# A graph attention layer in two stages: source terms from a table for every second pair of edge blocks, rings of eight blocks, and a normalisation moved from VectorE to ScalarE

## The chip, the cores and the metric

The kernel runs on one core of a Trainium2 chip. Its time is the device time of that core in microseconds (us); smaller is better. Everything is computed in float32.

## The reference, cut to what matters

50,000 nodes have 768 features each, seen as 12 heads of 64. 25,000 edges go from `src` to `dst`; `dst` is sorted. Nodes without an incoming edge get an empty sum.

```
ft  = einsum('nhd,ed->nhe', x, W_fc)          # per head
a1  = sum(ft * attn_l, -1)                    # source term,      [n, 12]
a2  = sum(ft * attn_r, -1)                    # destination term, [n, 12]
e   = leaky_relu(a1[src] + a2[dst], 0.2)
ee  = exp(e - segment_max(e, dst)[dst])
alpha = ee / segment_sum(ee, dst)[dst]
agg = segment_sum(alpha[:, :, None] * ft[src], dst)
res = einsum('nhd,ed->nhe', x, W_res)
out = layernorm(x + relu(res + agg))          # over 768 features, eps 1e-5
```

## The kernel before

The kernel has two stages with a barrier between them, and a short set-up ahead of both (lines 77 to 136), which transposes the weights, lays them out as block diagonal matrices and turns the attention vectors into `u_att`.

**The node stage** (lines 139 to 348) writes layernorm(x + relu(res)) for all nodes, as if no node had an edge. It works in 196 groups of 256 rows; a group is loaded as one transfer, each of the 128 partitions holding two rows, and is worked off as two halves of 128 rows. Per half, TensorE turns six 128x128 pieces of `xin` (line 241), ScalarE copies them out of PSUM to `xT` (266), TensorE multiplies each with the block diagonal `w_res` (230), VectorE adds relu of that to `xin` and sums the row (283), GpSimd makes the negative mean (341), ScalarE squares (258), GpSimd makes variance and rstd per group (331, 334), and VectorE normalises two groups later (318). SyncE issues one load (205) and one store (201) per group; six groups are in flight. The loop repeats six groups as one lap.

**The edge stage** (lines 354 to 901) recomputes the nodes that have edges, in 201 blocks of 128 edges: 196 of level 0, four of level 1 and one of level 2. A node whose edges lie across blocks is closed by the higher levels, whose inputs are the first and the last partial sum of each block below. Two blocks make a pair; the pairs of level 0 number 98. For each block GpSimd gathers the source rows `xs` and the destination rows `xd` from `x` (536) and at the end scatters the finished rows to the output (557). TensorE turns `xd` (592) and `xs` (600), each in six pieces, through one PSUM region, `turned`, which ScalarE copies to `xdT` (713) and `xsT` (719). The scores of a pair are matrix products of `xdT` and of `xsT` with `u_att` (632). VectorE forms the running maxima with two scans (812, 816), ScalarE the exponential (745), and TensorE turns the weights (661, 663), sums the denominators (670), sums the weighted source rows `y` by node (582) and projects (616 with `w_res`, 623 with `w_agg`). VectorE adds up (769), ScalarE squares (729), VectorE makes the variance (864), GpSimd rstd (566). Then VectorE normalises the first block of a pair (874) and ScalarE the second (757), for which VectorE makes the shift -mean*rstd (871).

What sets the order: each engine runs its own list of steps, one step per pair, written out by hand, and waits on semaphores. In a step, `now` is the pair that is projected, `soon` the next one, `later` the one after, `before` the one ahead of `now`; GpSimd gathers for the pair three steps ahead and scatters for the pair two steps back. An engine never passes over an instruction that waits. Buffers are rings of six blocks (three pairs). TensorE's list is unrolled over the whole stage; the others loop over three pairs.

## Time and profile before

| | |
|---|---|
| three timed runs | median 2038.17 us (2031.27 to 2042.53) |
| profiled execution | 2044.51 us, of which the span from first to last instruction is 2042.7 us |
| TensorE clock granted over the span | 0.986 |
| busy share of the span | PE 95%, PEld 90%, DVE 71%, ACT 72%, POOL 55% |
| node stage | about 10 to 807 us |
| edge stage | about 811 us to the end |

The profile page cuts the span into 40 slices. The first fifteen or so are the node stage, the others the edge stage:

```profile
PE   6999999999999996899999999999999999999995
DVE  5777777777777776476676666676676667766773
ACT  5888888888888886466666666666666666666663
POOL 2444444444444444466666665676676656666662
DMA  6999999999999997556666666676676667767751
```

Each digit is the busy share of one slice in tenths, 9 being 90% or more. PE is TensorE's matmul side and PEld its weight loads, DVE is VectorE, ACT ScalarE, POOL GpSimd and SP SyncE. A float32 matmul stands in the trace as two records, a transpose as one. Every engine but TensorE has idle slices in both stages, and idle time of an engine that nothing waits for costs nothing.

### The profile page before, as it was taken

The numbers are of one execution on the slowest core, as the hardware profiler recorded it, in microseconds if no ns is written. First come the engines' busy times: TensorE is split into PE (matmuls) and PEld (weight loads), VectorE is DVE, ScalarE is ACT, GpSimd is POOL, SyncE is SP. The second block draws the span as 40 slices with busy tenths as digits, with TensorE's granted clock in tenths as the row PEclk, the third lists the DMA queues.
The fourth block names the chain that finished last, engine by engine and source line by source line (L and its number), as shares of the span: only waits on it lengthen the run. The fifth ranks groups of instructions, "written<-read, shape, count | busy, mean of one in ns | idle before, by whom it ended". The sixth has DMA issues, their size and how long they took to land. (4 is left out here: it accounts for less than half of the span.)

```text
span 2042.7 us, 96677 instructions
## 1 busy us (share of the span) xinstructions
PE 1934.0 (95%) x36512; PEld 1835.8 (90%) x36512; DVE 1444.0 (71%) x4233; ACT 1476.6 (72%) x2383; POOL 1119.7 (55%) x1500
## 2 busy tenths in 40 slices
PE   6999999999999996899999999999999999999995
PEld 6999999999999996788888888898898888888894
DVE  5777777777777776476676666676676667766773
ACT  5888888888888886466666666666666666666663
POOL 2444444444444444466666665676676656666662
PEclk9999999999999998899999999999999999999998
DMA  6999999999999997556666666676676667767751
GB/s 245 389 394 395 392 395 394 396 394 392 394 396 390 397 395 292 167 158 170 174 188 183 194 188 188 192 206 189 197 214 199 200 189 207 210 195 211 213 163 46
DMA packets 138548, 535.71 MB, mean 262 GB/s; under 512 B 23449, under 2 KB 51771, under 8 KB 138290
## 3 DMA queue, kind: packets, MB, share of 16 engines
q1 hardware_dynamic: 90290, 323.01, 42.8%
q0 software_dynamic: 48000, 208.62, 32.9%
q8 instruction: 241, 3.95, 0.8%
q14 instruction: 17, 0.14, 0.0%
HBM read 325.37 MB, written 232.78 MB: 273 GB/s over the span
## 5 line engine op out<-in xcount | busy, mean ns | idle before, releaser
L230 PE MATMUL psum<-w_res,xT 128*128 128x128 f32 x4704 | 590.2, 275 | 2.1 <-DVE res L283 2.0
L230 PEld LDWEIGHTS psum<-w_res,xT 128*128 128x128 f32 x4704 | 557.0, 192 | 2.6 <-issue 2.2
L283 DVE SCALAR_TENSOR_TENSOR res<-psum,xin 128x768 f32<-128x768 f32 x392 | 375.4, 958 | 180.5 <-PE psum L230 180.5
L258 ACT ACTIVATE junk<-res,negmean 128x768 f32<-128x768 f32 x392 | 367.3, 937 | 90.1 <-POOL negmean L341 89.9
L341 POOL TENSOR_SCALAR negmean<-part 128x1 f32<-128x1 f32 x392 | 184.1, 470 | 412.0 <-DVE res L283 412.0
L536 POOL DMA_INDIRECT xd<-in_x_dram,idx x201 | 239.1, 1190 | 294.1 <-DVE res L769 257.0
L241 PE MATMUL psum<-ident,xin 128*128 128x128 f32 x2352 | 322.0, 273 | 8.6 <-DMA xin<-in_x_dram 8.6
L769 DVE SCALAR_TENSOR_TENSOR res<-psum,xd 128x384 f32<-128x384 f32 x402 | 208.2, 555 | 166.5 <-PE psum L623 165.7
L582 PE MATMUL psum<-same,y 128*128 128x128 f32 x2412 | 311.5, 279 | 7.9 <-issue 4.7
L266 ACT COPY xT<-psum 128x768 f32<-128x768 f32 x392 | 311.8, 795 | 9.1 <-PE psum L241 8.0
L582 PEld LDWEIGHTS psum<-same,y 128*128 128x128 f32 x2412 | 290.6, 195 | 9.3 <-issue 5.8
L708 ACT COPY aggT<-psum 128x768 f32<-128x768 f32 x201 | 160.8, 800 | 165.5 <-PE psum L582 164.8
L241 PEld LDWEIGHTS psum<-ident,xin 128*128 128x128 f32 x2352 | 271.5, 142 | 8.7 <-DMA xin<-in_x_dram 8.7
L536 POOL DMA_INDIRECT xs<-in_x_dram,idx x196 | 237.7, 1213 | 70.2 <-issue 47.6
L719 ACT COPY xsT<-psum 128x768 f32<-128x768 f32 x196 | 156.7, 799 | 159.8 <-PE psum L600 154.7
L318 DVE TENSOR_SCALAR res<-res,negmean,rstd 128x768 f32<-128x768 f32 x392 | 265.1, 677 | 2.0 <-POOL rstd L334 2.0
L557 POOL DMA_INDIRECT out_dram<-res,out_idx x201 | 208.6, 1038 | 75.2 <-issue 64.4
L623 PE MATMUL psum<-w_agg,aggT 64*64 64x64 f32 x9648 | 208.6, 221 | 30.7 <-issue 30.1
L623 PEld LDWEIGHTS psum<-w_agg,aggT 64*64 64x64 f32 x9648 | 183.5, 135 | 36.3 <-issue 34.3
L713 ACT COPY xdT<-psum 128x768 f32<-128x768 f32 x201 | 159.6, 794 | 72.9 <-PE psum L592 72.9
L793 DVE TENSOR_TENSOR y<-xs,alpha 128x768 f32<-128x768 f32 x201 | 192.4, 957 | 22.0 <-issue 10.7
L592 PE MATMUL psum<-ident,xd 128*128 128x128 f32 x1206 | 175.0, 282 | 20.7 <-DMA xd<-in_x_dram,idx 19.6
(88 smaller groups left out, 2583.6 us busy)
## 6 DMA issues: line engine op xcount, KB each, us to landing
xin<-in_x_dram SPq DMA_DIRECT2D x196, 768.0 KB, 7.4
out_dram<-res SPq DMA_DIRECT2D x195, 768.0 KB, 6.0
dst_row<-in_dst_rows_dram SPq DMA_DIRECT2D x100, 128.0 KB
apart<-apart_rows SPq DMA_DIRECT2D x402, 3.0 KB
xd<-in_x_dram,idx POOLq DMA_INDIRECT x201, 4.4
out_dram<-res,out_idx POOLq DMA_INDIRECT x201, 3.9
passed_terms<-wmd SPq DMA_DIRECT2D x200, 0.2 KB
xs<-in_x_dram,idx POOLq DMA_INDIRECT x196
```

Source lines behind the costliest of these rows:

```text
L230: last = nc.tensor.matmul(ps[:, c * P:(c + 1) * P], xT[:, t % 2, c * P:(c + 1) * P], w_res[:], start=True, stop=True)
L241: last = nc.tensor.transpose(xT_ps(t)[:, c * P:(c + 1) * P], xin[:, s, j, c * P:(c + 1) * P], ident[:])
L258: nc.scalar.activation(junk[:, j, :], res[:, s, j, :], ACT.Square, bias=negmean[:, s, j, :], accum_out=ssq[:, s, j, :]).then_inc(ssq_ready, 1)
L266: nc.scalar.copy(xT[:, t % 2, :], xT_ps(t)).then_inc(xT_copied, 1)
L283: nc.vector.scalar_tensor_tensor(out=res[:, s, j, :], in0=proj_ps(t), scalar=0.0, in1=xin[:, s, j, :], op0=ALU.max, op1=ALU.add, accum_out ...
L318: nc.vector.tensor_scalar(res[:, s, j, :], res[:, s, j, :], negmean[:, s, j, :], rstd[:, s, j, :], ALU.add, ALU.mult).then_inc(out_ready, 1)
L536: nc.gpsimd.indirect_dma_start(out=dest, out_offset=None, in_=x, in_offset=bass.IndirectOffsetOnAxis(ap=idx[:, e.s, k:k + 1], axis=0), bou ...
L557: nc.gpsimd.indirect_dma_start(out=out, out_offset=bass.IndirectOffsetOnAxis(ap=out_idx[:, e.s:e.s + 1], axis=0), in_=res2[:, e.s, :], in_ ...
L582: last = nc.tensor.matmul(zT[:, c * P:(c + 1) * P], y[:, b.i, c * P:(c + 1) * P], same[:, b.s, :], start=True, stop=True)
L623: last = nc.tensor.matmul(proj[to, i, c, :], aggT[at, b.i, c * P + D * j:c * P + D * j + D], w_agg[at, at], start=False, stop=(c == C - 1))
L769: last = nc.vector.scalar_tensor_tensor(out=res2[:, b.s, :].rearrange("p (c i e) -> p i c e", c=C, i=2)[:, i], in0=proj[:, i], scalar=0.0, ...
L793: nc.vector.tensor_tensor(y[:, b.i, :].rearrange("p (h d) -> p h d", d=D), xs[:, b.s, :].rearrange("p (h d) -> p h d", d=D), alpha[:, b.s ...
```

## The change

Three things are changed together.

First, the node stage now also computes the source term a1 of every node. The weight of the projection, `w_node`, has 130 columns per piece in place of 128; the two more columns give the terms of the piece's two heads. VectorE copies the 12 terms of a row out of PSUM into `terms` and, as the projection now lies in two PSUM banks with gaps, makes its sum in two instructions of 384 columns. SyncE stores `terms` of each group to a table in DRAM, 96 bytes per partition, behind the store of the rows.

Second, in the edge stage the rings hold eight blocks, four pairs to a lap, and the first and third pair of a lap are looked up: their source terms are gathered from the table (12 floats per edge) and brought into the scores by a product with the identity, and `xs` is neither turned nor copied nor multiplied with `u_att` for them. `xs` itself is still gathered, since the weighted sum needs it. GpSimd's step is put in another order.

Third, both blocks of a pair are normalised on ScalarE; VectorE makes the shift for both in one instruction.

The diff, cut to its core:

```
@@ set-up @@
+                nc.gpsimd.memset(w_node[:], 0.0).then_inc(s_const, 1)
+                for c in range(C):
+                    nc.vector.tensor_copy(w_node[0:D, c, 0:D], res_fc[0:D, :]).then_inc(s_wset, 1)
+                    nc.vector.tensor_copy(w_node[D:P, c, D:2 * D], fc_res[D:P, :]).then_inc(s_wset, 1)
...
+                        nc.vector.tensor_copy(w_node[half_rows, c, 2 * D + i:2 * D + i + 1], ups[half_rows, h:h + 1]
+                                              ).then_inc(s_uc, 1)
@@ node stage @@
+                        sp.dma_start(dram_rows(table, lap, s, H)[p0:P], terms[p0:P, s]).then_inc(stored[s], 16)
...
+                        wait(pe, terms_used, 2 * S * lap + t - 1)
-                            last = nc.tensor.matmul(ps[:, c * P:(c + 1) * P], xT[:, t % 2, c * P:(c + 1) * P],
-                                                    w_res[:], start=True, stop=True)
+                            last = nc.tensor.matmul(ps[:, c // 3, c % 3, :], xT[:, t % 2, c * P:(c + 1) * P],
+                                                    w_node[:, c, :], start=True, stop=True)
...
-                            nc.vector.scalar_tensor_tensor(
-                                out=res[:, s, j, :], in0=proj_ps(t), scalar=0.0, in1=xin[:, s, j, :],
-                                op0=ALU.max, op1=ALU.add, accum_out=part[:, s, j, :]).then_inc(proj_used, 1)
+                            nc.vector.tensor_copy(terms[:, s, j, :].rearrange("p (b c w) -> p b c w", b=2, c=3),
+                                                  ps[:, :, :, 2 * D:PAIR]).then_inc(terms_used, 1)
+                            for b in range(2):
+                                cut = slice(b * (F // 2), (b + 1) * (F // 2))
+                                last = nc.vector.scalar_tensor_tensor(
+                                    out=res[:, s, j, cut].rearrange("p (c w) -> p c w", c=3),
+                                    in0=ps[:, b, :, 0:2 * D], scalar=0.0, ...
@@ edge stage @@
-            R = 6
+            R = 8
...
+                    self.looked_up = self.level == 0 and self.k % 2 == 0
... GpSimd's step
-                        if (b := pair(2)) and b.w > 1:
-                            take_dst(b.blks[1])
+                        if b := pair(3):
+                            hold(pool, idx_set, b.p + 1)
+                            for e in b.blks:
+                                take_dst(e)
...
-                        if b := pair(3):
-                            hold(pool, idx_set, b.p + 1)
-                            take_src(b.blks[0])
...
                         if b := pair(3):
-                            take_dst(b.blks[0])
-                            if b.w > 1:
-                                take_src(b.blks[1])
+                            for e in b.blks:
+                                take_src(e)
+                            if b.looked_up:
+                                for e in b.blks:
+                                    hold(pool, score_done, e.p - RPAIR + 1)
+                                    gather(e, edge_terms[:, e.s, 0:H], 0, terms_in, table)
... ScalarE's step
-                        if before and before.w > 1:
+                        if before:
                             act.wait_ge(shift_set, before.p + 1)
+                            for e in before.blks:
+                                nc.scalar.activation(res2[:, e.s, :], res2[:, e.s, :], ACT.Identity,
+                                                     bias=shift2[:, e.s, :], scale=rstd2[:, e.s, :] ...
... VectorE
-                        e = b.blks[0]
-                        nc.vector.tensor_scalar(res2[:, e.s, :], res2[:, e.s, :], negmean2[:, e.s, :],
-                                                rstd2[:, e.s, :], ALU.add, ALU.mult).then_inc(norm_set, 1)
```

How the change stands in the instruction lists, at the places where it matters. GpSimd's list in the edge stage, one pair of the loop, before (xd and xs are the gathers, out_dram the scatters, rstd the power; ISA and REGISTER_ALU belong to waits):

```order
L536 DMA xd<-in_x_dram,idx 128x768
L56 ISA
L557 DMA out_dram<-res,out_idx 50000x768 x2
L56 ISA x2
L536 DMA xs<-in_x_dram,idx 128x768
L56 REGISTER_ALU
L566 TENSOR_TENSOR rstd<-var,half 128x2
L536 DMA xd<-in_x_dram,idx 128x768
L56 REGISTER_ALU
L536 DMA xs<-in_x_dram,idx 128x768
```

The same engine and place now, in a step that gathers for a looked-up pair:

```order
L566 DMA xd<-in_x_dram,idx 128x768
L58 REGISTER_ALU
L566 DMA xd<-in_x_dram,idx 128x768
L589 DMA out_dram<-res,out_idx 50000x768 x2
L58 REGISTER_ALU
L595 TENSOR_TENSOR rstd<-var,half 128x2
L566 DMA xs<-in_x_dram,idx 128x768 x2
L58 REGISTER_ALU
L566 DMA edge_terms<-source_terms,idx 128x12 x2
```

Both gathers of `xd` now stand first, both of `xs` behind the power, and two gathers from the table are added; four indirect transfers still stand ahead of the power. TensorE's list in the edge stage, from a pair's scores to its turned weights, in any step before:

```order
L632 MATMUL psum<-xdT,u_att 32x128 x12
L632 MATMUL psum<-xsT,u_att 32x128 x12
L592 MATMUL psum<-ident,xd 128x128 x6
L616 MATMUL psum<-w_res,xdT 64x64 x24
L623 MATMUL psum<-w_agg,aggT 64x64 x24
L600 MATMUL psum<-ident,xs 128x128 x6
L661 MATMUL psum<-ident,weightT 128x102
L663 MATMUL psum<-ident,top 128x102
```

The same stretch now, in a step whose `later` pair is looked up; in the other kind of step the second row is four small products of `edge_terms` instead, and the transposes of `xs` are there:

```order
L667 MATMUL psum<-xdT,u_att 32x128 x12
L667 MATMUL psum<-xsT,u_att 32x128 x12
L625 MATMUL psum<-ident,xd 128x128 x6
L651 MATMUL psum<-w_res,xdT 64x64 x24
L658 MATMUL psum<-w_agg,aggT 64x64 x24
L697 MATMUL psum<-ident,weightT 128x102
L699 MATMUL psum<-ident,top 128x102
```

The transposes of `xs` that stood between the projection and the turned weights are gone from this step (and once more at its end).

## Rows read from the trace of the kernel before

**Rows 1.** Windows: stretch, length, busy PE PEld DVE ACT POOL, clock, DMA share, GB/s

```profile
16.00:18.00 2.00, 2.00 (x12) 1.99 (x11) 0.00 (x0) 1.47 (x2) 0.00 (x0) 1.00 1.04 433
200.00:600.00 400.00, 400.00 (x3611) 400.00 (x3610) 312.95 (x603) 354.88 (x603) 181.90 (x401) 1.00 1.01 394
900.00:1900.00 1000.00, 958.73 (x24813) 879.27 (x24812) 692.34 (x2534) 655.11 (x1011) 643.94 (x592) 1.00 0.66 194
```

**Rows 2.** Waits of PE, 900 to 1900 us: total us, times, longest us

```profile
PE psum L623 <- issue: 28.5, 38, 2.3
```

**Rows 3.** Timeline of the node stage: start us, us, what, [idle before <-releaser]

```profile
399.83 0.80 ACT L266 COPY xT<-psum 128x768 f32<-128x768 f32 x1
401.17 0.96 DVE L283 SCALAR_TENSOR_TENSOR res<-psum,xin 128x768 f32<-128x768 f32 x1 [0.43 <-PE psum L230]
401.63 1.50 PE L230 MATMUL psum<-w_res,xT 128*128 128x128 f32 x12
402.06 0.68 DVE L318 TENSOR_SCALAR res<-res,negmean,rstd 128x768 f32<-128x768 f32 x1
```

**Rows 4.** Waits of SyncE and the DMA queue, 200 to 600 us

```profile
SPq L57 <- DVE res L318: 269.2, 100, 2.7
q1 hardware_dynamic: 28850, 157.56, 100.6%
```

**Rows 5.** The same DMA queue, 1000 to 1800 us: packets, MB, share

```profile
q1 hardware_dynamic: 22387, 9.71, 7.3%
```

**Rows 6.** Timeline of the set-up

```profile
6.34 0.23 DVE L128 COPY w_res<-psum 64x64 f32<-64x64 f32 x1
6.60 3.06 DVE L135 COPY u_att<-psum 64x1 f32<-64x1 f32 x24
9.95 3.01 SPq L205 DMA_DIRECT2D xin<-in_x_dram  x6
```

**Rows 7.** Line 661 alone, 834 to 1957 us: durations, first and last start

```profile
L661 PE MATMUL psum<-ident,weightT x96: 252/253/376, 834.6 to 1956.3; 102*128 102x102 f32 x96
```

**Rows 8.** Timeline of TensorE in the edge stage

```profile
1300.62 0.84 PE L632 MATMUL psum<-xsT,u_att 128*32 128x128 f32 x24
1301.39 0.88 PE L592 MATMUL psum<-ident,xd 128*128 128x128 f32 x6
...
1304.24 0.88 PE L600 MATMUL psum<-ident,xs 128*128 128x128 f32 x6
1304.95 0.25 PE L661 MATMUL psum<-ident,weightT 102*128 102x102 f32 x1
...
2001.81 0.40 PE L650 MATMUL psum<-ident,edge_terms 128*6 128x128 f32 x8
```

**Rows 9.** Groups by line, 900 to 1900 us: busy us, mean ns | idle before

```profile
L536 POOL DMA_INDIRECT xs<-in_x_dram,idx x169 | 205.7, 1217 | 51.5 <-issue 41.2 <-DVE var L864 10.4
L536 POOL DMA_INDIRECT xd<-in_x_dram,idx x168 | 201.2, 1198 | 250.6 <-DVE res L769 219.1 <-issue 21.6 <-DVE y L793 10.0
L557 POOL DMA_INDIRECT out_dram<-res,out_idx x170 | 175.6, 1033 | 51.8 <-issue 51.8
L757 ACT ACTIVATE res<-res,shift,rstd 128x768 f32<-128x768 f32 x84 | 86.8, 1034 | 0.0
L566 POOL TENSOR_TENSOR rstd<-var,half 128x2 f32<-128x2 f32 x85 | 62.1, 730 | 2.4
L871 DVE TENSOR_TENSOR shift<-negmean,rstd 128x1 f32<-128x1 f32 x85 | 13.2, 156 | 24.6 <-POOL rstd L566 23.8
```

**Rows 10.** Timeline of VectorE and TensorE in the edge stage

```profile
1304.94 0.55 DVE L769 SCALAR_TENSOR_TENSOR res<-psum,xd 128x384 f32<-128x384 f32 x1
1305.41 0.17 DVE L778 COPY passed_sums<-aggT 128x12 f32 x1
...
1320.21 0.96 DVE L793 TENSOR_TENSOR y<-xs,alpha 128x768 f32<-128x768 f32 x1
1322.68 1.50 PE L582 MATMUL psum<-same,y 128*128 128x128 f32 x12
```

More of the change, by code:

```diff
@@ L17 @@
 C = F // P
+PAIR = 2 * D + 2
 M2 = 96 + H // 2
@@ L434, in __init__ @@
                     self.p = pair.p
+                    self.looked_up = pair.looked_up
+                    self.turned = 2 * pair.half + (0 if pair.looked_up else m)
                 def pick(self):
@@ L456, in gnn_program, with reads_of_terms @@
             AHEAD, BEHIND = 4, 3
+            TURNED = 2 * (LEVELS[0] // 4)
+            assert LEVELS[0] % 4 == 0
+            def reads_of_terms(n):
+                return sum(1 for k in range(n % R, n + 1, R) if k >= LEVELS[0] or k // 2 % 2 == 0)
             def needs(level, j):
@@ L533, in take_src, with gather @@
                             gather(e, xs[:, e.s, :], 0, xs_in)
-                    def gather(e, dest, k, done):
+                    def gather(e, dest, k, done, source=x):
                         nc.gpsimd.indirect_dma_start(
-                            out=dest, out_offset=None, in_=x,
+                            out=dest, out_offset=None, in_=source,
                             in_offset=bass.IndirectOffsetOnAxis(ap=idx[:, e.s, k:k + 1], axis=0),
@@ L587, in turn_dst @@
                         pe.wait_ge(xd_in[b.s], b.uses)
[L588 removed]
+                        wait(pe, xdT_set, b.n)
+                        wait(pe, xsT_set, TURNED if b.level else b.turned)
                         if b.level:
[L590 removed]
+                            wait(pe, sums_taken, b.n - LEVELS[0])
                         for c in range(C):
@@ L641, in score_pair @@
                             score_part(b, 1, xdT, lambda e: e.s)
-                            pe.wait_ge(xsT_set, b.blks[-1].n + 1)
+                        if not b.level and not b.looked_up:
+                            pe.wait_ge(xsT_set, b.blks[-1].turned + 1)
                             last = score_part(b, 0, xsT, lambda e: e.i)
@@ L715, in take_src @@
                     def take_src(b):
+                        if b.looked_up:
+                            return
                         if not b.level:
-                            act.wait_ge(xs_turned, b.n + 1)
+                            act.wait_ge(xs_turned, b.turned + 1)
                             wait(act, score_done, b.p)
@@ L889, in step @@
                             take_weights(soon)
+                        if b := pair(4):
+                            nc.vector.tensor_copy(idx[:, b.slots, :], all_cols[:, b.pick(), :]).then_inc(idx_set, 1)
                         if before:
-                            normalise(before)
+                            shift(before)
                             nc.vector.tensor_copy(out_idx[:, before.slots], all_cols[:, before.pick(), 2]
```

57 lines of the change are left out of this document (31 added, 26 removed).

## Prediction

> **What bounds the kernel now.** I read the windows of busy time first, because the two stages have different limits. In the node stage TensorE is busy for all of 400 us and issues 3611 records in them, 110.8 ns each; 18 of these make a half of a group, 1.994 us, and the clock granted is 1.00, the 2.4 GHz level. The DMA engines stand at a share of 1.01 in the same stretch [rows 1]. So there two resources are full, and the reader should see that VectorE (313 of 400 us), ScalarE (355) and GpSimd (182) are not. That TensorE is the one that sets the pace shows in the other engines' waits: VectorE stands 0.43 us before each sum until the projection is done, while TensorE waits for nobody [rows 3]. How near the DMA is to being the bound is the question of this stage: the engines moved 433 GB/s at a share of 1.04 when only loads ran, which is 416 at a share of 1.00, against 394 now [rows 1].
>
> In the edge stage the reader should look at the idle time of TensorE and what ended it. It is busy 959 of 1000 us, and what is left is put down to "issue", mostly ahead of the projection with 28.5 us [rows 1, 2]: it waits for its own instructions, not for an engine. GpSimd is busy only 644 of 1000 us, but its own row is misleading: each indirect transfer has an idle 0.305 us of "issue" ahead of it (51.8 us over 170 scatters), which no other work can use, and its one real wait is for VectorE's sum, 219 us [rows 9]. A pair takes 11.81 us, from 95 steps between the first and the last start of line 661 [rows 7]; two pairs, the new unit, take 23.62.
>
> **Set-up.** Twelve copies of 64x64 are added at 0.26 us from start to start, and twelve of one column at 0.128 (3.06/24): 3.1 + 1.5 = 4.6 us [rows 6]. They stand on the path: the last copy ends at 9.66 and the first load of the next block goes out at 9.95. Counted in full, +4.6 us. The added memset on GpSimd runs while TensorE waits for the weights and is counted at nothing; uncovered it would be under 1 us.
>
> **Node stage, engines.** The matrix products get 130 columns in place of 128. If a record's time goes with its columns, 110.8 ns become 112.5; over 12 records and 392 halves that is +8.1 us. If the loading of weights paces them, it is nothing, since that stays at 128. I take 8.1. VectorE had 0.89 us from the start of the sum to that of the normalisation and 0.68 for the latter [rows 3]. Now it has a copy of 0.17, two sums at 0.47 each and the same 0.68 [rows 3, 10]: 1.79 of the 2.01 us of a half, so it stays hidden; if this cover were gone, each 0.1 us per half would cost 39 us. The row sums come about 0.3 us later, and with them ScalarE's square and the next copy to `xT`; that copy ended at 400.63 and its projection began at 401.63 [rows 3], so a whole microsecond covers it. The extra wait and issue on SyncE lie in 269 us of waiting out of 400 [rows 4].
>
> **Node stage, DMA.** A group now also writes 128 packets of 96 bytes, eight on each of 16 engines. The trace has no such store in a full stretch. From below, their bytes alone are 4 ns a packet at 416 GB/s over 16 engines: 0.03 us a group. From above, the short packets of the same queue in the edge stage take 41.7 ns each (7.3% of 16 x 800 us over 22387 packets) [rows 5]: 0.33 us. These average 434 bytes; without the 338 bytes that a table packet lacks, 13 ns at the same rate, 28.7 ns are left, 0.23 us a group. I take that, as it is the nearest row. The need of a group before lies between 3.78 us (394/416 of its period) and 3.99; with 0.23 added, 4.01 to 4.22, against TensorE's 4.03. I take the middle, 4.11: the DMA becomes the bound by a little, +0.12 us over 196 groups, **+24 us**, in which TensorE's 8.1 is contained. Bounds: +8 (TensorE alone) and +45 (4.22).
>
> The Trainium skill ("DMA: Bandwidth & Descriptors", Specifications) names 512 bytes as the least transfer for line rate, below which a DMA engine reads, modifies and writes. No run here shows it for stores; by that rule the second rival below comes about.
>
> **Edge stage, TensorE.** A looked-up pair loses twelve transposes, 0.71 us for six (from 1304.24 to 1304.95), and the 24 source records of the scores, 0.77 us (1300.62 to 1301.39). It gains eight short records, which take 0.40 us with their pipeline [rows 8]; inside a stream I count 0.25. Net 1.42 + 0.77 - 0.25 = 1.94 us per looked-up pair. If TensorE alone set the pace, two pairs would take 21.7 us, and 49 looked-up pairs would bring 95 us.
>
> **Edge stage, GpSimd.** Over two pairs it now issues 14 indirect transfers: 4 x 1.198 for `xd`, 4 x 1.217 for `xs`, 4 x 1.033 for the scatters, and two gathers from the table that the trace does not have; they carry as many descriptors and few bytes, so I take 1.1 each, between the scatter's and the gather's. With two powers of 0.73 and 14 times 0.305 ahead of the transfers: 4.79 + 4.87 + 4.13 + 2.20 + 1.46 + 4.27 = **21.7 us** [rows 9]. That is as much as TensorE now needs. An engine that had 219 us of slack per 1000 becomes a second bound.
>
> Two engines with equal sums but unequal steps lose to each other. GpSimd needs some 12.2 us in a step with table gathers and 9.5 in the other, TensorE 11.3 and 10.4. So GpSimd ends every second step 0.9 us late, and with it the power, on which VectorE waits before the shift (23.8 us in all now [rows 9]); behind the shift stand the shares and `y`, which TensorE needs first in its next step. `y` ended at 1321.17 and was used from 1322.68 [rows 10], 1.5 us of cover, of which a step without `xs` transposes takes 1.42. So I count most of the 0.9, 0.6 us, as lost per two pairs: 22.3 us, a gain of 1.3 over 49 double pairs, **-65 us**. Bounds: 21.7 (-95) and 23.6 (nothing).
>
> ScalarE takes over one normalisation of 1.03 us a pair and loses two copies in every second pair; it is busy 655 of 1000 us and does it at the end of its step, where it waits for the next sums [rows 1, 9]. Counted at nothing; if this cover were gone, 1 us a pair, 98 us. The larger rings loosen waits that TensorE does not show [rows 2]: nothing. At the end of the kernel and at the barrier I count +1 (a slower last normalisation, one more store to land), and for the first pairs -2, whose `xd` is gathered first.
>
> **The sum.** +4.6 + 24 - 65 - 1 = -37 us. It is made against the profiled execution, 2044.5 us, whose span is 2042.7 with 1.8 around it; that execution is 6 us above the median of the three runs, 2038.2. From the median I predict **2001 us**. Its own range, from -75 to -8 by leaning half the terms to their bounds, is 1963 to 2030.
>
> **Rivals.**
> *TensorE alone.* GpSimd's lateness is covered everywhere, and the DMA keeps pace: +4.6 + 8 - 95 - 1 = -83, 1955 us. For it: TensorE waits for no engine now, and its "issue" idle, 41 us over 85 pairs or 1.0 us per two [rows 1, 7], is slack in which GpSimd could catch up. Against it: the sum of GpSimd has nothing to spare.
> *The table store stops the node stage.* If every short packet costs twice the 41.7 ns, as one read and one write, a group needs 0.67 us more: 4.45 to 4.66, middle 4.55, +110 us, and in all +49: 2087 us, slower. It decides from 52 ns a packet on, where a group takes 4.30 and the stage eats the whole gain. For it: the DMA is full now. Against it: the nearest packets are cheaper. The rule of the skill named above would act in this way.
> *The edge stage keeps its pace.* If GpSimd's lateness reaches every step through the shift, two pairs stay near 23.6 and the added work remains: +28, 2066 us, slower. For it: VectorE already waits for the power. Against it: there is cover in every second step.
>
> **How the numbers follow.** Forecast 0.56, TensorE alone 0.16, table store 0.13, unchanged edge stage 0.15. A measurement of this kernel can tell about 0.5% (10 us) from no change. The forecast's range is faster but for its upper edge, and the two bad rivals fall within 10 us of no change when mild: faster 0.70, within 0.5% 0.12, slower 0.18. The range that holds 8 in 10 goes from most of the TensorE-alone case to the milder half of the bad ones: 1958 to 2058.
>
> **What would show it.** In the windows of the node stage: records of TensorE at 110.8 ns with a DMA share of 1.0 and a wait for `xin` if the DMA is the bound, no wait if it is not; a half at 2.01 us or at 2.06. In the edge stage: starts of the turned weights 22.3 us apart over two pairs; GpSimd's 219 us of waiting for VectorE nearly gone, VectorE's wait for the power grown several times, and a new wait of TensorE for `y`. Table gathers far from 1.1 us, or VectorE without its wait in the node stage, would prove a step wrong. A node stage over 860 us long or an edge stage as long as before would make the whole prediction wrong.

## The result, and the profile after

The changed kernel takes 2025.6 us (median of 15 runs, 2019.8 to 2034.1) against 2040.8 of the kernel before in the same sessions: a ratio of 0.993, 95% interval 0.9917 to 0.9946. It is faster by some 14 us; 37 were forecast. The profiled execution has a span of 2024.9 us against 2042.7. The windows of it that answer to [rows 1]:

```profile
200.00:600.00 400.00, 400.00 (x3603) 400.00 (x3601) 342.68 (x1201) 342.69 (x601) 188.02 (x400) 1.00 1.02 397
900.00:1900.00 1000.00, 932.52 (x24290) 844.23 (x24287) 667.47 (x2523) 681.29 (x1045) 723.65 (x698) 0.99 0.69 201
```

The waits of TensorE from 900 to 1900 us, which answer to [rows 2] (`w_agg` products now L658, turned weights L697, sums by node L614, transposes of `xs` L635):

```profile
PE psum L658 <- issue: 32.6, 32, 3.8
PE psum L697 <- ACT weightT L783: 8.1, 17, 0.6
PE psum L697 <- issue: 7.4, 17, 2.3
PE psum L614 <- issue: 6.0, 7, 1.7
PE psum L635 <- issue: 4.9, 2, 2.7
```

Ahead of the turned weights the kernel before had this alone:

```profile
PE psum L661 <- issue: 2.1, 2, 2.0
```

VectorE's wait for the power, and two groups of GpSimd in the same stretch, against [rows 9]:

```profile
DVE shift L908 <- POOL rstd L595: 12.1, 22, 1.8
```

```profile
L566 POOL DMA_INDIRECT xd<-in_x_dram,idx x175 | 194.6, 1112 | 145.3 <-DVE res L808 91.3 <-issue 52.8 <-DVE idx L925 1.2
L566 POOL DMA_INDIRECT edge_terms<-source_terms,idx x88 | 94.3, 1072 | 26.8 <-issue 25.9 <-DVE idx L925 0.9
```

The DMA queue of the node stage, 200 to 600 us, against [rows 4]:

```profile
q1 hardware_dynamic: 43255, 158.71, 101.7%
```

The node stage issues as many TensorE records as before. In the edge stage TensorE is busy less and its stops are longer: those put down to "issue", ahead of the products with `w_agg` (now L658), grew from 28.5 us in 38 pieces to 32.6 us in 32, and a new wait stands ahead of the turned weights (now L697). GpSimd still waits 91 us for VectorE's sums ahead of the `xd` gathers (219 before), so it is not a bound, and VectorE's wait for the power fell from 23.8 to 12.1. The places at which the span was cut are the first and last transposes of the node stage and the turned weights (duration min/median/max, first and last start):

```profile
L254 PE MATMUL psum<-ident,xin x2352: 272/273/474, 18.2 to 805.3; 128*128 128x128 f32 x196
L697 PE MATMUL psum<-ident,weightT x96: 252/278/379, 837.5 to 1929.9; 102*128 102x102 f32 x96
```

| part of the span, us | before | after | change | forecast |
|---|---|---|---|---|
| to the first transpose (set-up) | 14.5 | 18.2 | +3.7 | +4.6 |
| node stage, first to last transpose | 784.1 | 787.1 | +3.1 | +24 |
| to the first turned weights | 36.1 | 32.2 | -3.9 | -2 |
| 95 pair steps | 1121.6 | 1092.3 | -29.3 | -65 |
| the rest | 86.5 | 95.1 | +8.6 | +1 |
| span | 2042.7 | 2024.9 | -17.8 | -37 |

To see what became of TensorE's relief, I cut its edge stage (900 to 1900 us) into runs of matmuls on one tile and took each kind of run, by its tile and the one ahead of it, at the 10th percentile of its length: that is its "row without stops". What the runs take above it are stops inside runs, what stands ahead of them above its own 10th percentile are waits between runs. Per pair, in us:

| kernel | row without stops | inside runs | between runs | step |
|---|---|---|---|---|
| before | 10.90 | 0.82 | 0.12 | 11.86 |
| after | 10.00 | 1.11 | 0.36 | 11.48 |
| after, a second profile | 10.04 | 1.05 | 0.35 | 11.45 |

The row fell by 0.90, near the 0.97 of the forecast (1.94 in two pairs); 0.53 of it came back. If the runs are told apart by their number of matmuls too, the rows are 10.8 and 10.0, so these figures hold to about 0.1 us. Over all 95 steps the mean step fell from 11.81 to 11.50 us, a little less than in this stretch.

"Stops over 350 ns inside runs", named below, are the times from one matmul's start to the next one's in the same run, where they are longer than that, summed from 834 to 1935 us: 52 us before, 62 after and 56 in the second profile.

### The profile page after: what moved, and what is told of

The parts are those of the page before. It is cut to its first block, busy times and chain, and to the rows that moved or that the text cites. A ratio compares the mean times of both kernels' runs of the same rounds, so it can differ in the third digit from the quotient of the medians.

```text
span 2024.9 us, 95643 instructions
## 1 busy us (share of the span) xinstructions
PE 1878.4 (93%) x35140; PEld 1772.5 (88%) x35140; DVE 1453.8 (72%) x5333; ACT 1464.0 (72%) x2386; POOL 1200.5 (59%) x1599
## 4 chain that ended last, share of the span: by engine, by line
PE 49%; issue 6%; DVE 2%; ACT 1%; POOL 0%; DMA 0%; DVEq 0%; POOLq 0%; ACTq 0%
PE psum L614 13%; PE psum L658 8%; PE psum L651 8%; PE psum L625 7%; PE psum L667 5%; PE psum L635 4%; PE psum L706 2%; PE psum L697 1%; PE psum L686 1%; DVE res L808 0%; PE psum L699 0%; DMA xd<-in_x_dram,idx 0%; DVE top L855 0%; DVE y L832 0%; DVE ahead L851 0%
## 5 line engine op out<-in xcount | busy, mean ns | idle before, releaser
L243 PE MATMUL psum<-w_node,xT 128*128 128x130 f32 x4704 | 592.8, 275 | 2.2 <-DVE res L301 2.2
L243 PEld LDWEIGHTS psum<-w_node,xT 128*128 128x128 f32 x4704 | 559.0, 191 | 2.5 <-issue 2.4
L362 POOL TENSOR_SCALAR negmean<-part 128x1 f32<-128x1 f32 x392 | 202.6, 517 | 405.3 <-DVE res L301 404.2
L301 DVE SCALAR_TENSOR_TENSOR res<-psum,xin 128x384 f32<-128x384 f32 x784 | 401.4, 550 | 0.0
L614 PE MATMUL psum<-same,y 128*128 128x128 f32 x2412 | 322.2, 285 | 10.5 <-issue 6.0
L566 POOL DMA_INDIRECT xd<-in_x_dram,idx x201 | 223.0, 1109 | 174.2 <-DVE res L808 103.9
L614 PEld LDWEIGHTS psum<-same,y 128*128 128x128 f32 x2412 | 296.2, 198 | 17.2 <-issue 8.8
L658 PE MATMUL psum<-w_agg,aggT 64*64 64x64 f32 x9648 | 217.9, 222 | 35.6 <-issue 34.8
L566 POOL DMA_INDIRECT xs<-in_x_dram,idx x196 | 216.5, 1104 | 50.6 <-issue 46.7
L658 PEld LDWEIGHTS psum<-w_agg,aggT 64*64 64x64 f32 x9648 | 188.8, 135 | 45.5 <-issue 39.1
L795 ACT ACTIVATE res<-res,shift,rstd 128x768 f32<-128x768 f32 x201 | 195.9, 1026 | 2.7 <-DVE shift L908 2.7
L651 PEld LDWEIGHTS psum<-w_res,xdT 64*64 64x64 f32 x9648 | 162.4, 135 | 39.6 <-issue 38.9
```

The source lines that it names most:

```text
L243: last = nc.tensor.matmul(ps[:, c // 3, c % 3, :], xT[:, t % 2, c * P:(c + 1) * P], w_node[:, c, :], start=True, stop=True)
L301: last = nc.vector.scalar_tensor_tensor(out=res[:, s, j, cut].rearrange("p (c w) -> p c w", c=3), in0=ps[:, b, :, 0:2 * D], scalar=0.0, in ...
L566: nc.gpsimd.indirect_dma_start(out=dest, out_offset=None, in_=source, in_offset=bass.IndirectOffsetOnAxis(ap=idx[:, e.s, k:k + 1], axis=0) ...
L614: last = nc.tensor.matmul(zT[:, c * P:(c + 1) * P], y[:, b.i, c * P:(c + 1) * P], same[:, b.s, :], start=True, stop=True)
L651: last = nc.tensor.matmul(proj[to, i, c, :], xdT[at, b.s, c * P + D * j:c * P + D * j + D], w_res[at, at], start=(c == 0), stop=False)
L658: last = nc.tensor.matmul(proj[to, i, c, :], aggT[at, b.i, c * P + D * j:c * P + D * j + D], w_agg[at, at], start=False, stop=(c == C - 1))
```

## The experiments

Each is the changed kernel with one edit, unless said otherwise. Ratios are to the kernel before, timed beside it; the changed kernel, timed again among them, stood at 0.9934 (0.9912 to 0.9957).

**The look-ups alone.**

```
-                    self.looked_up = self.level == 0 and self.k % 2 == 0
+                    self.looked_up = False
... and the counts that go with it
```

> The changed kernel, but no pair takes its source terms from the table (the table is still made and stored): rings of eight, the new order of GpSimd and both normalisations on ScalarE stay. It prices the look-ups alone. Theory A (what was given back lies in TensorE's own row: the wait for the exponential that the removed transposes used to cover, and its own instruction fetch; rings, order and ScalarE cost nothing): a pair step of 11.8 us in the stretch 900 to 1900 us, as before the change, and about 2050 us in all (2025 plus the 29 us that 95 steps gained, within 6). Theory C (the ring, the order or the normalisation on ScalarE take back part of what the look-ups give): the step is over 12.0 us and the whole 2065 us or more. Theory C' (it is they that gained, not the look-ups): 2035 us or less.

2043.0 us, ratio 1.0041 (1.0021 to 1.0061). The step is 11.66 us, with 0.78 inside runs and 0.05 between. By the time it is theory A: against 0.993 the look-ups are worth 1.1%, 22 us, and all else that was changed costs 8 us together. But the step is 0.14 us shorter than theory A has it (over all 95 steps 11.66 against 11.81 before). Two profiles of one edge stage, with the second table below, differ by more (11.28 and 11.46), so whether rings, order and the normalisations on ScalarE gain a little in the step is not shown. The longer stops and the wait ahead of the turned weights come with the look-ups.

**All pairs looked up.**

```
-                    self.looked_up = self.level == 0 and self.k % 2 == 0
+                    self.looked_up = self.level == 0
... and the counts that go with it
```

> The changed kernel with every pair of the first level looked up, not every second one: TensorE loses the rest of the transposes and score products of the sources, GpSimd gains two more gathers for every second pair. Theory A (TensorE's row sets the step, GpSimd has room): TensorE loses another 0.9 us a pair on the mean and waits for the exponential in every step now (0.3 us a pair more), so a step goes from 11.5 to between 10.6 and 11.2 us, the whole to between 1940 and 2000 us; GpSimd's wait for VectorE's sums falls from 91 us but stays over 20 us in 1000. Theory B (GpSimd sets the step, as the forecast's 22.3 us for two pairs had it): two more gathers of 1.07 us for two pairs, so the step is 0.5 us longer or more, 12.0 us, and the whole 2060 us or more.

2061.5 us, ratio 1.0137 (1.0113 to 1.016), the step 11.95 us. VectorE's and TensorE's largest waits, then GpSimd's costliest group, 900 to 1900 us:

```profile
DVE shift L908 <- POOL rstd L595: 207.8, 84, 3.4
PE psum L614 <- DVE y L832: 117.4, 77, 2.5
```

```profile
L566 POOL DMA_INDIRECT edge_terms<-source_terms,idx x167 | 205.6, 1231 | 50.9 <-issue 31.1 <-DVE res L808 19.8
```

Here GpSimd is the bound, in the way the prediction described: it has no real wait left (the 19.8 us stand in 65 pieces of at most 0.3 us, as long as its usual "issue"), VectorE waits 208 us for the power and TensorE 117 us for `y`. Two pairs take 23.9 us, against 24.5 by the forecast's sum (21.7 and two more gathers of 1.1 + 0.305). So its price was near, 0.6 us too high, and theory A's claim of room was not right; but it binds at sixteen transfers in two pairs, not at the fourteen of the change, where VectorE's wait is 12 us.

**The node stage: a second table.**

```
+                        sp.dma_start(dram_rows(table2, lap, s, H)[p0:P], terms[p0:P, s]).then_inc(stored[s], 16)
... and the counts of the stores
```

> The changed kernel, but each group of nodes stores its table rows twice, into two tables. It doubles the suspected cost of the stores in the node stage. Theory A (the DMA engines hold 128 more packets of 96 bytes a group without the stage getting longer, TensorE's row sets it): the node stage stays within 4 us of 787 us. Theory D (the forecast's: the stage is as long as its packets take, 29 ns each over 16 engines): 128 packets more a group are 0.23 us a group, 45 us in 196 groups, the whole 2065 us or more.

2012.9 us, ratio 0.9894 (0.9862 to 0.9927). The queue of 200 to 600 us, then the transposes with first and last start:

```profile
q1 hardware_dynamic: 57650, 159.73, 102.7%
```

```profile
L256 PE MATMUL psum<-ident,xin x2352: 272/273/473, 18.1 to 804.6; 128*128 128x128 f32 x196
```

The stage is no longer: 786.5 us. Theory D falls. 28,850 packets took 100.6% of 16 x 400 us [rows 4], 43,255 took 101.7% and 57,650 take 102.7%: 4.9 and 4.4 ns for each table packet, where 28.7 were counted. That the whole was 8 us faster nobody expected. A repeat, expected like this:

> The kernel with two tables once more. Theory P (where data and lists lie in memory sets how often TensorE's list comes late, and the second table moves them): again 0.987 to 0.992 of the kernel before, under the lean set-up's or level with it, stops over 350 ns inside runs near 40 us. Theory Q (its 0.9894 was the spread between sessions): 0.992 to 0.997, stops of 50 us or more.

gave 0.9892 (0.9871 to 0.9913), but 64 us of stops over 350 ns in its trace, against 40 in the first. The time speaks for P, the trace for Q; why it is faster stays open.

**The wait ahead of the turned weights.** In steps whose later pair is looked up it goes behind the second block's sums:

```
+                        late = bool(later and later.looked_up)
+                        if soon and not late:
                             turn_weights(soon)
                         if b:
                             sum_by_node(b)
+                        if soon and late:
+                            turn_weights(soon)
+                        if lb and late:
+                            turn_dst(lb)
```

> The changed kernel with one change of TensorE's order, in the steps whose later pair is looked up: the transposes of the weights come behind the products of the second block's sums, and the second block's transposes of the destination rows come ahead of the denominators. Theory A (the wait for the exponential ahead of the turned weights costs 0.2 us a pair): this wait falls under 0.05 us a pair, a step goes from 11.5 to 11.3 us, the whole from 2025 to about 2007 us (2000 to 2013). Theory B (another engine sets the step): the wait only moves, the whole within 4 us of 2025.

2026.8 us, ratio 0.996 (0.9939 to 0.9981): the wait went, stops over 350 ns inside runs rose from 62 to 74 us, and nothing was gained. A gentler form puts it between the halves of the sums:

```
+                        if cut:
+                            sum_by_node(b, range(cut))
                         if soon:
                             turn_weights(soon)
                         if b:
-                            sum_by_node(b)
+                            sum_by_node(b, range(cut, C))
```

> The changed kernel, but in steps whose later pair is looked up the transposes of the weights stand between the first and the last six products of the second block's sums, so that three quarters of a us lie between the first block's products and the exponential's use, and the denominators stay where they are. Theory A (the wait ahead of the turned weights is worth 0.2 us a pair): the wait falls from 24 us to under 5, the whole by 10 to 19 us against the changed kernel. Theory A' (as the run with the late weights showed, the stops for instructions grow by what a wait loses): the wait goes, stops inside runs grow by 10 us or more, the whole within 6 us of the changed kernel.

2022.5 us, ratio 0.9928 (0.9902 to 0.9954). The wait is gone here too, between runs 0.19 a pair are left of 0.36, but the row without stops rose by 0.11, since the tile is changed twice more, and stops inside runs by 0.06. Theory A falls: the time is that of theory A', though the stops grew by less than it expected.

**One block normalised on VectorE again.**

```
-                            for e in before.blks:
+                            for e in before.blks[1:]:
... VectorE, in shift(b)
+                        nc.vector.tensor_scalar(res2[:, e.s, :], res2[:, e.s, :], negmean2[:, e.s, :],
+                                                rstd2[:, e.s, :], ALU.add, ALU.mult).then_inc(norm_set, 1)
```

> The changed kernel with the first block of each pair normalised on VectorE again, as before the change; the second stays on ScalarE. It prices that part alone. Theory A (TensorE's row sets the step): 0.67 us a pair more on VectorE between the shift and the shares, which end ahead of TensorE's need by 0.3 us on the mean at most; up to 0.3 us a pair lost, 0 to 28 us, 2026 to 2050 us in all, and the wait at the denominators' successors on TensorE grows. Theory C (ScalarE's later exponential costs more than VectorE's relief gives): 2010 to 2020 us, with the wait ahead of the turned weights (25 us in 950) under 12 us.

2021.4 us, ratio 0.9924 (0.9899 to 0.995): no difference that can be told. Where a pair is normalised didn't matter.

**TensorE's list.** The stops are "issue". The list of the edge stage comes in packets of 16 KB on a queue of its own (packets, MB, share of 16 engines, 900 to 1900 us; before, then after):

```profile
q8 instruction: 199, 3.26, 1.3%
```

```profile
q8 instruction: 195, 3.19, 1.3%
```

After, 3.19 MB over 48,577 records of matmuls and weight loads are 66 bytes for each, so it is TensorE's list. In the node stage, where it loops, there are no such packets. A stop in the timeline of after, and the window behind it:

```profile
949.86 0.98 PE L658 MATMUL psum<-w_agg,aggT 64*64 64x64 f32 x41
953.08 0.34 PE L658 MATMUL psum<-w_agg,aggT 64*64 64x64 f32 x7 [2.24 <-issue]
```

```profile
953.00:957.00 4.00, 3.92 (x26) 3.86 (x27) 1.89 (x11) 0.80 (x1) 3.08 (x4) 0.58 0.54 137
```

The engine stops in the middle of a run with all operands there, and the granted clock falls to its lower level, 1.2 GHz, for 3.4 us. Between the first and the 96th turned weights the clock stands there for 34 us after and 10 before; 10 of the 34 are the end of a drop that began at 810 us, between the two stages.

The trace has the landing of every packet, and it settles what these stops are. In the 95 steps of the changed kernel TensorE stood idle inside runs for 50.7 us, in pieces of over 0.1 us; 50.4 us of them end 1.2 to 1.7 us after a packet of the list has landed, with packets landing some 5 us apart (38.8 of 38.8 us in the kernel before). Of its idle time between runs, 21.4 us (5.8 before), 6.8 us end so. Ahead of the turned weights it is 5.0 of 17.0 us; of the other 34 waits there, all but one, 11.9 us, end 0.41 to 0.48 us after the exponential. So the stops inside runs are the wait for the list, and most of the new wait between runs is the wait for the exponential.

A loop in place of the list:

```
-                    walk_through(step)
+                    walk(pe, step)
```

> The changed kernel with TensorE's edge stage written as a loop over laps of four pairs, as the other engines have it, in place of one list of all pairs. The order of its work is the same. Theory A (the stops inside TensorE's runs are its wait for its own instructions, 213 packets of 16 KB in the edge stage): if a lap's list stays on the chip, these packets go, as they are gone in the node stage where TensorE loops, the stops inside its runs (62 us in all over 350 ns each) fall under 20 us, the clock's drops with them, and the whole is 1970 to 2000 us; if the list is fetched again in each lap, packets and stops stay and the whole is 2015 to 2045 us. Theory B (the stops come from something else, such as transfers that collide with TensorE's reads): packets gone, stops still 50 us or more.

2135.2 us, ratio 1.0478 (1.0451 to 1.0506). The packets stayed (212), and so did the stops; each lap begins with 3.2 to 4.7 us of waiting, 3.8 on the mean, which no theory had priced (TensorE's largest wait, 900 to 1900 us):

```profile
PE psum L614 <- issue: 71.2, 33, 4.7
```

The dense runs cut in two (the same for block b):

```
+                        if a:
+                            project_node(a)
                         if la:
                             turn_dst(la)
                         if a:
-                            project(a)
+                            project_sums(a)
```

> The changed kernel with each block's 48 products of 64 by 64 cut into two runs of 24: the products of the node's own row go ahead of the next pair's transposes, those of the sums behind them. The same instructions in all. Theory A (stops fall into the densest stretch of TensorE's list, 32 of 62 us inside the products of the sums, since there most instructions are used up in a microsecond): stops over 350 ns inside runs fall from 62 us to 45 us or less, and the whole by 8 to 20 us against the changed kernel. Theory B (the stops are set by the fetches alone, wherever the dense stretch lies): the stops move to other lines, their sum stays within 10 us of 62, the whole within 6 us of the changed kernel.

2020.5 us, ratio 0.9911 (0.989 to 0.9933). Stops over 350 ns inside runs fell from 62 to 34 us, as A has it, but the row rose by 0.64 us a pair, from changes of the tile and new waits, and the time is theory B's. The same edit in looked-up steps alone, with the split of the sums above and the lean set-up shown below:

> The changed kernel with the split of the run before, in the same steps the products of the nodes' own rows ahead of the next pair's transposes and those of the sums behind them, and the set-up's copies of columns in 10 strided instructions in place of 48. Theory A: set-up 2 us shorter; the stops inside runs fall to 45 us or less, since half of the dense runs are cut in two, and the wait ahead of the turned weights to under 5 us; the clock drops for under 20 us in the 95 steps; the whole 1985 to 2008 us (0.973 to 0.985 of the kernel before). Theory A' (a wait that goes comes back as a stop): 2010 to 2025 us.

2021.8 us, ratio 0.9916 (0.9888 to 0.9944): A' again; 62 us of stops, the row 0.30 higher.

More instructions for the same multiplications:

```
+                                for k in range(0, D, D // 2):
+                                    last = nc.tensor.matmul(proj[to, i, c, k:k + D // 2], ..., w_res[at, D * i + k:...])
```

> The changed kernel with each of a block's 24 products of the node's own row cut into two of 32 columns: the same multiplications in twice as many instructions (96 more products a pair of blocks' own row and sums together stand at 144 against 96). Theory A (TensorE's stops are its wait for its own instructions): about a sixth more packets of instructions in the edge stage, stops over 350 ns inside its runs at 90 us or more against 55 to 62, and the step longer than the 11.5 us by this besides what the extra instructions take themselves (0 to 0.7 us a pair). Theory B (the stops have to do with something else): packets rise, stops stay within 12 us of 58; the step is longer by the instructions alone.

2336.6 us, ratio 1.1454 (1.1419 to 1.1488). TensorE's waits, then the packets, 900 to 1900 us:

```profile
PE psum L660 <- issue: 73.6, 59, 2.6
PE psum L652 <- issue: 19.9, 25, 2.3
```

```profile
q8 instruction: 204, 3.34, 1.4%
```

Stops inside runs rose from 62 to 138 us in a stretch of the same length, or from 0.65 to 1.8 us a pair: theory A, though the step grew by 3.2 us where 0.7 and the stops were expected. Of that 1.4 us are the products themselves: 48 of 32 columns take 1.42 us a block, twice the 0.71 of 24 with 64, so they go by their number. The packets a millisecond hardly rose, with a list a third longer.

Smaller scatters, which leave out the edge stage's rows of the result:

```
-                                    out=out, ... in_=res2[:, e.s, :], in_offset=None,
+                                    out=small_out, ... in_=res2[:, e.s, 0:D], in_offset=None,
```

> The changed kernel, but the edge stage's scatters move 64 of a row's 768 values, into a tensor of their own, so the edge stage's rows of the result are left out. The same instructions on every engine, a third less to move in the edge stage. Theory A1 (the instructions come late since their packets stand behind the rows that the gathers and scatters move): stops inside TensorE's runs fall from 55 to 62 us to 40 or less, the whole by 10 us or more against the changed kernel. Theory A2 (how long a fetch takes doesn't depend on the rows moved; the list is used up faster than it is refilled): stops stay within 12 us of 58, the whole within 6 us of the changed kernel.

57 us of stops: A2. The rows that the scatters move are not what delays the list. (Its 2019.2 us, ratio 0.9895, is 8 us under the changed kernel, a little more than A2 allowed.)

Increments that nothing waits for:

```
+                            if c < C - 1:
+                                pe.sem_inc(padding, 1)
... and two behind each transpose in turn_dst
+                            for _ in range(2 * (c < C - 1)):
+                                pe.sem_inc(padding, 1)
```

> The changed kernel with 30 semaphore increments a pair added to TensorE's list, between the transposes of the destination rows and between the products of the sums, where each matmul takes 0.11 us and the list is used up slowest. Nothing waits for them and they do no work. Theory S (the step is as long as the supply of TensorE's list, 20.4 ns an instruction): 590 instructions a pair in place of 560, a step of 12.05 us in place of 11.47, the whole about 55 us longer, 2070 to 2090 us. Theory A (only stops in the dense runs and the wait for the exponential cost time): 0 to 12 us longer, since an increment is hidden beside a matmul of 0.11 us.

2147.0 us, ratio 1.0531 (1.0512 to 1.0551): twice theory S's price. The increments cost time of their own (the row rose by 0.2 us a pair), and stops inside runs rose from 62 to 97 us. So instructions without work do cost, but not at one rate for each. With them the list is as long as that of the kernel before, 236 packets from 834 us on in both, and the step is 12.63 us against 11.81: the length of the list alone doesn't set the step, and S as a fixed rate falls.

Half as many products, in the changed kernel and in the one before:

```
-                            for i, j in QUARTERS:
-                                at, to = slice(D * i, D * i + D), slice(D * j, D * j + D)
-                                last = nc.tensor.matmul(proj[to, i, c, :], xdT[at, b.s, c * P + D * j:c * P + D * j + D],
+                            for i in range(2):
+                                at = slice(D * i, D * i + D)
+                                last = nc.tensor.matmul(proj[:, i, c, :], xdT[at, b.s, c * P:(c + 1) * P],
```

> The changed kernel with each block's 48 products of 64 by 64 by 64 made 24 of 64 by 128 by 64 (all 128 edges of a block in one product, the two heads still in the two halves of the array): the same multiplications, 192 instructions a pair fewer of 560. Theory S: the supply would allow 7.5 us a pair, so TensorE's own row sets the step, 10.0 us a pair without stops, or GpSimd's (20.8 us for two pairs with its gaps): a step of 10.2 to 10.9 us, stops over 350 ns inside runs under 20 us, the whole 1900 to 1970 us. Theory L (a product takes by its size, and the taller ones are no faster for their work than the small ones): the runs of products take twice as long each, the step stays at 11.3 us or more, the whole 2010 us or more.

> The kernel before, with the same 24 taller products a block in place of 48. Theory S: its step falls from 11.8 us to TensorE's own row, 10.8 us without stops, the whole to 1940 to 1965 us; and the changed kernel with these products is then faster than this one by more than the 14 us that the change gave: by 30 to 60 us, as forecast for the edge stage less the set-up and the end. Theory L: 2030 us or more. Theory B (with the supply lifted GpSimd sets the changed kernel's step at 10.6 us or more): the changed kernel with these products is faster by less than 20 us.

2154.6 us (ratio 1.0561, 1.0537 to 1.0585) and 2218.9 us (1.0875, 1.0858 to 1.0893). Theory L has the time: a run of these products takes 1.24 to 1.28 us in place of 0.66 to 0.71. But the stops are gone, in both. The windows of the changed kernel with these products, then of the one before with them:

```profile
900.00:1900.00 1000.00, 999.06 (x14470) 931.07 (x14468) 609.62 (x2283) 620.05 (x944) 638.28 (x629) 1.00 0.62 179
```

```profile
900.00:1900.00 1000.00, 999.71 (x14718) 941.00 (x14717) 611.20 (x2234) 577.03 (x891) 557.51 (x521) 1.00 0.57 168
```

And their packets, in the same order:

```profile
q8 instruction: 117, 1.92, 0.8%
```

```profile
q8 instruction: 120, 1.97, 0.8%
```

TensorE has no stop over 350 ns inside a run, and in these windows the clock has no drop. And now the same change is worth 64 us, not 14: the step falls from 13.45 to 12.71, by 0.87 of the row less 0.14. With the same look-ups, gathers, rings and normalisations the gain is nearly whole when TensorE's list keeps up. The experiment has a limit: the row is 2.6 us a pair longer, so GpSimd, VectorE and the exponential have that much more time as well. Alone it doesn't tell the list from them; for the stops inside runs the landings of the packets, above, do.

**A shorter set-up.** Its 48 copies in 10 strided instructions, one of them shown:

```
+                nc.vector.tensor_copy(w_node[0:D, :, 0:D], res_fc[0:D, :].unsqueeze(1).to_broadcast([D, C, D]) ...
```

> The changed kernel with the set-up's copies of columns in 10 strided instructions in place of 48, and nothing else changed. Every theory: first transpose at 13.1 us in place of 18.2, all else as it was, 5 us less than the changed kernel: 0.988 to 0.993 of the kernel before. Whether 5 us can be told from nothing, with stops that differ by as much between executions, is open.

2022.5 us, ratio 0.9899 (0.9871 to 0.9927). The first transpose starts at 13.2 us, 5.0 earlier; it beats the kernel before surely, the changed kernel by about the uncertainty, so a gain over that one is not shown by the time. With the halved products as well it measured 2146.1 us, 8.5 under those alone, where 5 were expected.

## Why the prediction was wrong

*Set-up.* +4.6 forecast, +3.7 measured: right within 1 us.

*Node stage.* A step that failed is the price of a table packet: 28.7 ns, from the time of short packets on the same queue in the other stage, against 4.4 to 4.9 measured, close to the lower bound of 4. So the DMA never became the bound. The 8.1 us for 130 columns were not there either: 3603 records in 400 us against 3611 is 0.2%. +3.1 in place of +24. The Trainium skill ("DMA: Bandwidth & Descriptors", Specifications) names 512 bytes as the least transfer for line rate; these 96-byte stores were well under it and cost nothing that the stage showed, even doubled, and the rival built on that rule didn't come.

*To the first turned weights.* -2 forecast, -3.9 measured, but not for the reason given, that `xd` is gathered first: the kernel without look-ups gathers in this order too and takes 36.0 us here, against 36.1 before.

*Edge stage, TensorE.* 0.97 us a pair forecast, 0.90 measured on the row without stops: right.

*Edge stage, GpSimd.* The sum of its row was 21.7 us for two pairs. With its transfers as they measured in the changed kernel (1.112 us for `xd`, 1.111 for `xs`, 1.026 for a scatter, 1.072 for a table gather) and the same gaps it is 20.9, and two pairs took 22.95. So it had 2 us of room, the 91 us that it still waits, and the 0.6 us of lateness forecast for two pairs was not there. It is not far from being the bound: TensorE's row without stops is 20.0 us for two pairs.

*Edge stage, what was left out.* The prediction read TensorE's "issue" [rows 2] rightly as its wait for its own instructions, and then held it for a remainder, in the first rival even for slack. This is the step that failed and cost most: -65 forecast, -29 measured. Stops inside runs grew by 0.29 us a pair and waits between runs by 0.24, together 50 us in 95 steps; without stops the same change brought 69 us in these steps. Idle time is 12 us of these 50 inside runs (38.8 to 50.7) and 16 between them (5.8 to 21.4). The rest are matmuls that took longer than in the row without stops, some of them at the lower clock; it was not taken apart further. The look-ups take away transposes and score products, in which the list is used up more slowly (12 records of matmuls and weight loads in 0.6 us, and 48 in 0.57), and leave the runs of small products (192 records in 1.4 us). That these follow each other closer, and so run the list dry for longer, is argued from these densities and not shown: over the whole stretch the list is used up no faster than before, 48.6 records a us against 49.6. The prediction also left out that the transposes of `xs` covered the exponential. Of the 17.0 us ahead of the turned weights 11.9 are the wait for it and 5.0 the list. Moving that wait away brought nothing in two forms: in one the stops rose from 62 to 74 us, in the other the row rose by 0.11 us a pair. It is gone in the kernels with half the products, where the products ahead of it take 1.2 us longer. The clock stood at its lower level for 34 us in place of 10, which is in these numbers.

*The end.* +1 forecast, +8.6 measured. 2.7 of it lie between the 96th and the last turned weights, with the clock at 0.94 in both kernels; the rest behind them, where the end takes 19.2 us before and 25.1 after. Without the look-ups it is 21.9, so about half of this rest comes with them; by what way stays open.

*The whole.* The mechanism named for the gain was right, and its size; the terms that were to take from it were the wrong ones. Node stage and GpSimd took less, the list more. That the forecast of the whole is not further off is in part luck: 21 us too many for the node stage and 36 too many gained in the edge stage stood against each other.

## What to carry to other kernels

Idle time put down to "issue" in an engine with an unrolled list can be a bound of its own; whether it is can be read from the trace, by whether the stops end a fixed time after a packet of the list has landed. If work is taken out of the thin parts of such a list and the dense parts stay, part of the gain can come back as stops; so count the instructions a microsecond in the densest runs beside the busy time. A wait that is moved away pays only if what stands behind it could start.

## What the runs showed of the hardware

A packet of TensorE's list took 0.96 us (median, after), and an engine that had run dry went on 1.3 to 1.5 us after it had landed. Packets started no closer than 3.3 us to each other in any kernel without a loop there, and a lap that jumped back waited 3.8 us. With 195, 199 and 204 packets in 1000 us for lists of 558, 586 and 749 records a pair, the supply looks limited near 3.3 KB a us over a longer time; that is an estimate, and with packets 3.3 us apart 300 could have come. With 117 and 120 packets there was no stop. The Trainium skill ("Runtime: NRT & Kernel Launch", Instruction fetch mechanics) says that fetches of 16 KiB are mostly hidden and that a taken branch breaks the prefetch. The trace agrees with the size and with the branch; the fetches are not hidden in this list, with 52 us of stops inside runs before and 62 after.

Products of 64 by 64 went at 29 ns each whether they had 64 columns or 32, and products with all 128 edges took 52 ns. Five of the seven drops of TensorE's clock between the first and the 96th turned weights of after stood right behind idle times of 2.2 to 2.7 us, and each of these lasted 3.4 us.
